# Routing weights of the first expert layer spread by DMA from DRAM, with the routing moved forward by three chunks

**Trace summary.** How to read it: one execution, slowest core, us unless ns; L and a number is a source line. 1 busy time by engine, 2 the same in 40 slices (tenths; PEclk the granted TensorE clock), 3 DMA queues, 4 the chain that set the end, 5 groups by cost and what they waited for, 6 DMA issues and landing times.

```text
span 1278.3 us, 17034 instructions
## 1 busy us (share of the span) xinstructions
PE 1062.9 (83%) x4796; PEld 785.6 (61%) x4796; DVE 903.4 (71%) x2728; ACT 614.6 (48%) x1199; POOL 639.9 (50%) x583
## 2 busy tenths in 40 slices
PE   4999999978889999999765479999278863999990
PEld 3777777646666777777544267777156652777770
DVE  6888877868887887887544357777469863677774
ACT  4445444444444445444311046766256630666663
POOL 2555555533324555555457715655404675356661
PEclk9999999989998999999855579999689985999995
DMA  9940000000000000000001357674410114676736
GB/s 318 417 191 1 0 0 0 1 0 1 1 1 1 1 1 0 0 0 0 1 33 49 115 198 245 217 246 156 123 34 20 37 43 141 217 244 208 245 115 212
DMA packets 44855, 122.47 MB, mean 96 GB/s; under 512 B 8240, under 2 KB 21168, under 8 KB 38896
## 3 DMA queue, kind: packets, MB, share of 16 engines
q1 hardware_dynamic: 34800, 100.92, 22.2%
q0 software_dynamic: 9984, 20.73, 5.2%
HBM read 30.92 MB, written 42.27 MB: 57 GB/s over the span
## 4 chain that ended last, share of the span: by engine, by line
PE 35%; DVE 12%; POOL 11%; DMA 8%; issue 7%; ACT 6%; DVEq 0%; POOLq 0%; ACTq 0%; SPq 0%
PE bank L775 8%; PE bank L776 7%; PE bank L777 7%; DMA y_rows<-ysb,to_row 6%; POOL slot_rows L489 6%; POOL y_rows L509 5%; PE bank L781 3%; PE bank L838 2%; DVE lo L1756 1%; PE bank L1021 1%; ACT work L653 1%; DVE xn L1217 1%; DMA y_pairs<-y_rows 1%; DVE work L1464 1%; PE bank L1116 1%
## 5 line engine op out<-in xcount | busy, mean ns | idle before, releaser
L454 POOL TENSOR_TENSOR lo<-work,hi 128x512 fp32r<-128x512 f32 (+1 forms) x176 | 226.1, 1284 | 234.3 <-ACT hi L584 234.2
L509 POOL DMA_INDIRECT y_rows<-ysb,to_row x184 | 186.4, 1013 | 162.1 <-DVE ysb L1725 118.2
L584 ACT ACTIVATE hi<-work 128x512 fp32r<-128x512 f32 (+1 forms) x176 | 111.1, 631 | 115.5 <-DVE work L1415 115.2
L775 PE MATMUL bank<-xh,w_high 128*128 128x512 f32 (+1 forms) x352 | 155.8, 443 | 1.7 <-ACT work L590 1.5
L489 POOL DMA_INDIRECT slot_rows<-row,pos x128 | 125.1, 977 | 60.3 <-issue 34.6
L590 ACT ACTIVATE work<-bank 128x512 f32<-128x512 f32 (+1 forms) x176 | 102.7, 593 | 107.3 <-PE bank L777 107.3
L1400 DVE TENSOR_TENSOR work<-work,bank 128x512 f32<-128x512 f32 (+1 forms) x176 | 120.1, 683 | 47.1 <-ACT work L590 38.8
L1756 DVE TENSOR_TENSOR lo<-work,hi 128x512 fp32r<-128x512 f32 x184 | 126.8, 691 | 21.8 <-ACT hi L655 18.1
L776 PE MATMUL bank<-xl,w_high 128*128 128x512 f32 (+1 forms) x352 | 140.0, 398 | 0.0
L777 PE MATMUL bank<-xh,w_low 128*128 128x512 f32 (+1 forms) x352 | 140.0, 398 | 0.0
L653 ACT ACTIVATE work<-bank,staged 128x512 f32<-128x512 f32 x184 | 129.6, 705 | 8.4 <-PE bank L777 8.1
(11 more groups left out here) (220 smaller groups left out, 2367.3 us busy)
## 6 DMA issues: line engine op xcount, KB each, us to landing
staged<-experts SPq DMA_DIRECT2D x46, 1028.0 KB, 5.0
slot_rows<-row SPq DMA_DIRECT2D x1, 19008.0 KB, 51.5
xg<-slot_rows SPq DMA_DIRECT2D x46, 264.0 KB, 4.0
y_pairs<-y_rows SPq DMA_DIRECT2D x16, 512.0 KB, 5.1
experts_raw<-w_all SPq DMA_DIRECT2D x2, 2048.0 KB, 14.0
y_rows<-ysb,to_row POOLq DMA_INDIRECT x184, 2.4
w_raw<-w_all SPq DMA_DIRECT2D x4, 520.0 KB, 7.4
slot_rows<-row,pos POOLq DMA_INDIRECT x128, 2.3
```

The costliest lines, as they stand in the source:

```text
L454: nc.gpsimd.tensor_tensor(lo[0:M, n, :], work[0:M, 1, n, :], hi[0:M, n, :].bitcast(F32), ALU.subtract).then_inc(s_ul, 1)
L509: nc.gpsimd.indirect_dma_start(y_rows[:], bass.IndirectOffsetOnAxis(to_row[:, t % 4, b:b + 1], 0), ysb[:, t % 2, b, :], None).then_inc(m_s ...
L584: A(hi[0:M, n, :], work[0:M, 1, n, :], ACT.Copy).then_inc(s_uh, 1)
L775: MM(dst, w_hi, x_hi, start=start, stop=False)
```

**Timings so far.**

| what | value |
|---|---|
| time, median of 3 runs | 1282.54 us (1281.3 to 1282.67) |
| profiled execution: its time, and its span | 1280.07 us, 1278.3 us |
| TensorE, matmul busy, share of the span | 1062.9 us, 83% |
| VectorE / ScalarE / GpSimd busy | 903.4 / 614.6 / 639.9 us |
| in 100 to 160 us (60 us): TensorE / VectorE / ScalarE / GpSimd busy | 60.00 / 49.40 / 28.22 / 33.23 us |
| in 100 to 160 us: granted TensorE clock, share of DMA time | 1.00, 0.00 |
| VectorE multiplies by the routing weight with 128 rows (10 in a group), 400 to 620 us | 73, mean 683 ns: 10 in 30.1 us |
| GpSimd low part (L454) | x176, mean 1284 ns |

**Reference program.**

```python
logits = x @ gate_w.T
rw, sel = top_k(softmax(logits), 2)
rw = rw / rw.sum(axis=-1, keepdims=True)
combine = zeros((N, 16)).at[arange(N)[:, None], sel].set(rw)
g, h = split(einsum('nd,edf->nef', x, w_gate_up), 2, axis=-1)
expert_out = einsum('nef,efd,ne->nd', silu(g) * h, w_down, combine)
shared = silu(x @ s_gate.T) * (x @ s_up.T) @ s_down.T * sigmoid(x @ shared_gate_w.T)
# whole model: x += 0.5*L0_ffn; x += L0_attn; x += 0.5*L0_ffn; x += 0.5*L1_ffn; x += L1_attn; x += 0.5*L1_ffn
```

**Patch.** The selector matmuls `spread0` go. SyncE writes the 17 rows of routing weights of a group to a small DRAM array, waits for the write, and reads each row back broadcast over 64 partitions, two transfers of 128 KB for a chunk, into a ring of three buffers in SBUF; VectorE multiplies by these. The weights are no longer split into a high and a low part. Transposes, logits and routing of the next group come two or three chunks sooner and use the freed PSUM banks. The zeroing of `slot_rows` (19 MB, one transfer) becomes 24 transfers, issued between the groups of the first stage, and the loads of the second layer's weights come behind the transfers of the first group.

```diff
+EMPTY = 24
...
+CB_RING = 3
...
+    comb_rows = nc.dram_tensor("comb_rows", (2 * (E0 + 1), GTOK), F32)
...
+        spread = sb("spread", [P, CB_RING, GTOK])
+        sel_raw = sb("sel_raw", [64, P])
+        sel = sb("sel", [64, P], F32R)
...
-        combT = sb("combT", [64, 2, GTOK], F32R)
+        combT = sb("combT", [E0 + 1, 2, GTOK])
...
-        cm = sb("cm", [P, TILES, P], F32R)
+        cm = sb("cm", [P, TILES, E0 + 1])
...
+            def spread_group(g, f):
+                r, p = GROUPS * f + g, g % 2
+                rows_of = comb_rows[p * (E0 + 1):(p + 1) * (E0 + 1), :]
+                sp.wait_ge(s_ct, r + 1)
+                sp.dma_start(rows_of, combT[:, p, :]).then_inc(s_cw[p], 16)
+                sp.wait_ge(s_cw[p], 16 * (r // 2 + 1))
+                for k in range(PAIRS + 1):
+                    if k >= CB_RING:
+                        sp.wait_ge(s_u, r * N0 + k - CB_RING + 1)
+                    elif r:
+                        sp.wait_ge(s_u, r * N0 if k == CB_RING - 1 else (r - 1) * N0 + PAIRS - 1 + k)
+                    for h in (0, 1):
+                        e = min(2 * k + h, E0)
+                        sp.dma_start(spread[h * F0:(h + 1) * F0, k % CB_RING, :], rows_of[e:e + 1, :].broadcast_to([F0, GTOK]))\
+                            .then_inc(s_cb[k % CB_RING], 16)
+
+            spread_group(0, 0)
             sp.dma_start(experts_raw[:, :, H1:2 * H1], w1_in.rearrange("p (e c) -> p e c", e=E1)).then_inc(s_raw1, 16)
             sp.dma_start(experts_raw[:, :, 3 * H1:4 * H1], w2_in.rearrange("p (e c) -> p e c", e=E1)).then_inc(s_raw2, 16)
             sp.dma_start(experts[:, :, 4 * H1:].bitcast(F32), bias_in).then_inc(s_tail, 16)
             sp.dma_start(ids[:], ids_in).then_inc(s_ids, 16)
             sp.wait_ge(s_row0, 1)
-            zeros = row[:].rearrange("p b j c -> p (b j c)").unsqueeze(1).broadcast_to([P, SLOT_ROWS // P // (ROW_RING * TILES), ROW_RING * TILES * ROW])
-            sp.dma_start(slot_rows[:].rearrange("(p n a) c -> p n (a c)", p=P, a=ROW_RING * TILES // BLOCKS), zeros).then_inc(s_zero, 16)
+            zeros = row[:].rearrange("p b j c -> p (b j c)")
+            empty = slot_rows[:].rearrange("(p n a) c -> p n (a c)", p=P, a=ROW_RING * TILES // BLOCKS)
+            for g in range(1, GROUPS):
+                spread_group(g, 0)
+                for n in range(g - 1, EMPTY, GROUPS - 1):
+                    sp.dma_start(empty[:, n, :], zeros).then_inc(s_zero, 16)
+            for g in range(GROUPS):
+                spread_group(g, 1)
...
-                    if k == 7 and nxt:
+                    if k == 5 and nxt:
                         route_exp(nxt[2])
-                    if k == 1 and nxt:
+                    if k == 0 and nxt:
                         power(s_ve, s_rstd, m + 1, 1 - p)
...
-                A(combT[:, p, :], RB[0:64, :], ACT.Copy).then_inc(s_ct, 1)
+                A(combT[:, p, :], src[0:E0 + 1, :], ACT.Copy).then_inc(s_ct, 1)
...
-                    if nxt and k == 4:
-                        take_xT(mn, pn)
-                    if nxt and k == 10:
-                        take_comb(r0, rn, mn, pn)
+                    if nxt and k == 2:
+                        take_xT(mn, pn, FT)
+                    if nxt and k == 8:
+                        take_comb(r0, rn, mn, pn, CT)
...
-                transpose4(RB, lambda j: cm[:, j, :].bitcast(F32)).then_inc(s["combT"], 1)
+                transpose4(dst, lambda j: cm[:, j, :], E0 + 1).then_inc(s["combT"], 1)
...
-            def spread0(m, r, p, k):
-
-                if k >= N0:
-                    return spread0(m + 1, r + 1, 1 - p, k - N0)
-                if k > PAIRS:
-                    return
-                if k == 0:
-                    pe.wait_ge(s_ct, m + 1)
-                if k >= 2:
-                    pe.wait_ge(s_u, r * N0 + k - 1)
-                elif not is_first(r):
-                    pe.wait_ge(s_u, (r - 1) * N0 + PAIRS if k == 0 else r * N0)
-                MM(CB2[(p + k) % 2][:], sel[:, k, :], combT[:, p, :], start=True, stop=True).then_inc(s_cb, 1)
...
-                    if k + 1 < N0:
-                        spread0(m, r, p, k + 1)
                     if k + 2 < N0 + last:
                         up0(m, r, p, k + 2)
-                    if k + 1 == N0 and last:
-                        spread0(m, r, p, N0)
                     if k:
                         down0(r, p, k - 1)
                     elif not is_first(g):
                         down0(r - 1, 1 - p, N0 - 1)
                     if k == 1 and not is_first(g):
                         out_T(s_yT, r)
-                    if nxt and k == 2:
-                        pe.wait_ge(s_xo, m + 1)
-                        front_T(mn, pn)
-                    if nxt and k == 4:
-                        logits0(mn, rn, pn)
-                    if nxt and k == 9:
-                        comb_T(r0, rn)
+                    if nxt and k == 1:
+                        front_T(mn, pn, FT)
+                    if nxt and k == 3:
+                        logits0(mn, rn, pn, FT)
+                    if nxt and k == 7:
+                        comb_T(r0, rn, CT)
...
-                ch.mark(V.tensor_scalar(cm[:, :, 0:w], src, 0.5, None, ALU.mult))
-                yield
-                ch.need()
-                V.scalar_tensor_tensor(cm[:, :, LO:LO + w], src, 0.5, cm[:, :, 0:w].bitcast(F32), ALU.mult,
-                                       ALU.subtract).then_inc(s["comb"], 1)
-
-            def route0(ch, r):
-                yield from route_max(ch, r0, r, E0, E0 + 1)
+                V.tensor_scalar(cm[:], src, 0.5, None, ALU.mult).then_inc(s["comb"], 1)
+                yield
+
+            def route0(ch, r, src=RB):
+                yield from route_max(ch, r0, r, E0, E0 + 1, src)
...
-                        if k == 2:
+                        if k == 1:
                             norm_of(mn, gn, pn)
-                        if k >= 6:
-                            some(routing, 2)
+                        if k >= 4:
+                            some(routing, 3)
                     if to == 0 and 6 <= k < N0 - 1:
...
-                    dve.wait_ge(s_cb, r * (PAIRS + 1) + min(k, PAIRS) + 1)
+                    kc = min(k, PAIRS)
+                    dve.wait_ge(s_cb[kc % CB_RING], 16 * 2 * ((PAIRS + 1) // CB_RING * r + kc // CB_RING + 1))
                     dve.wait_ge(s_t, r * N0 + k + 1)
                     if soon0(p, k) and not (isinstance(g, int) and g == 0 and k < 3):
                         dve.wait_ge(s_ul, r * N0 + k - 2)
-                    V.tensor_tensor(U, S, CB2[(p + min(k, PAIRS)) % 2][0:M, :], ALU.mult).then_inc(s_u, 1)
+                    V.tensor_tensor(U, S, spread[0:M, kc % CB_RING, :], ALU.mult).then_inc(s_u, 1)
                     if nxt and k == 0:
                         all_of(ahead)
                     if k == 2 and (not isinstance(g, int) or g > 0):
                         add_out(g - 1, m)
-                    if nxt and k == 4:
-                        split(mn, pn)
-                    if nxt and k >= 5:
-                        some(routing, 2)
-                    if nxt and k == 9:
+                    if nxt and k == 2:
+                        split(mn, pn, FT)
+                    if nxt and k >= 3:
+                        some(routing, 3)
+                    if nxt and k == 6:
                         all_of(routing)
...
-K0C = 18
+K0C = 17
...
```

More of the change, by code:

```diff
@@ L153, in program @@
             pass
-        with nc.sbuf_tensor("sel_raw", [64, PAIRS + 2, P], F32) as sel_raw:
-            pass
-        sel = sb("sel", [64, PAIRS + 2, P], F32R)
+        spread = sb("spread", [P, CB_RING, GTOK])
+        sel_raw = sb("sel_raw", [64, P])
+        sel = sb("sel", [64, P], F32R)
         xn = sb("xn", [P, 2, TILES, D])
@@ L198, in program @@
         Y0, CB, TB, RB = bank[4], bank[5], bank[6], bank[6]
-        CB2 = [bank[5], bank[7]]
+        FT, CT = bank[5], bank[7]
         def cst(name, rows=P):
@@ L227, in program @@
         s_up, s_silu, s_t, s_u, s_uh, s_ul, s_dn = (sem("s0_" + n) for n in ("up", "silu", "gated", "scaled", "high", "low", "down"))
-        s_gate, s_cb = sem("s0_gate"), sem("s0_comb_bc")
+        s_gate = sem("s0_gate")
+        s_cw = [sem(f"s0_comb_rows_written{p}") for p in (0, 1)]
+        s_cb = [sem(f"s0_comb_spread{b}") for b in range(CB_RING)]
         s_row0, s_zero = sem("s_row_ring_zero"), sem("s_slot_rows_zero")
@@ L495, in route_rows @@
             def route_rows():
-                pool.wait_ge(s_zero, 16)
+                pool.wait_ge(s_zero, 16 * EMPTY)
                 route_power(0)
@@ L545, in w0_high, with take_xT, take_comb @@
                 A(w0h[:, part], w0raw[:, part], ACT.Copy).then_inc(s_wh, 1)
-            def take_xT(m, p):
+            def take_xT(m, p, src=TB):
                 act.wait_ge(s_T, m + 1)
-                A(xT[:, p, :], TB[:], ACT.Copy)
-                A(xh[:, p, :], TB[:], ACT.Copy).then_inc(s_xh, 1)
```

(46 more changed lines are left out.)

**Estimate beforehand.** TensorE bounds the kernel before, VectorE and GpSimd come next; 42 us saved over 16 groups less about 17 us of latency leaves 25 us: 1257 us, 8 times in 10 between 1222 and 1300.

**After the run.** Slower: a run takes 4.4% more time than it did.

The changed kernel takes 1336.84 us (median of 4 runs, 1332.82 to 1340.44), against 1281.92 us before (1278.92 to 1282.67). The ratio is 1.0438, with a 95% interval of 1.0411 to 1.0466: slower by 55 us.

What follows compares the result with a forecast made beforehand.

Steps and rivals of the forecast that it cites:

- The selectors: Nine selector matmuls in a group on TensorE: up to 5.9 us, so TensorE alone would need some 24.2 us.
- a group takes 27.5 us: Forecast time of a group after the change, against 30.1 us before: 2.6 us saved, 42 us over 16 groups.
- The exclusion: VectorE's multiply with both operands in SBUF and GpSimd's low part run one after the other: 0.68 + 1.28 us.
- 1.96 us a chunk: Multiply on VectorE plus low part on GpSimd, one after the other, in each chunk.
- these 21.6 us a group: Multiply and low part one after the other, 1.96 us of each chunk, taken over a group.
- norm and routing: Further work in each group, estimated at about 4 us more than the 21.6 us of multiply and low part.
- imperfect packing: Allowance in each group that brought the forecast group time to 27.5 us; 1.9 us.
- Latency: Waits for transfers at stage starts, in the first stage's second group and from zeroing: together about 17 us given back.
- the second group: First stage's second group waits behind 4 MB of weight loads that start late in the first group: some 10 us.
- each start: Both stages start with a write and a read through DRAM: about 3 us each.
- the zeroing: 51.5 us in all, spread over seven groups ahead of their weights: may add a few us.
- The strongest way to the other side: Each multiply waits for the low part before it: 2.8 us a chunk, 31 us a group, about 1314 us; slower overall 0.24.

**Why the prediction was wrong.**

**The main cause** is the new order of the routing, and the prediction's sum had no term for it. In the kernel before, with only this order changed (steps in the chunk of the logits instead of the next, three in a half chunk instead of two, and the exponentials, transposes and copy of the weights that follow one chunk sooner), the time rose from 1280.5 to 1331.0 us, or by 4.0%; the whole change cost 4.4%. In the changed kernel, a gentler order (the steps one chunk later and two at a time, and what follows one chunk later) brought the time down to 1293.9 us, 1.3% over the kernel before, with all else of the change in place. So adding the order to the old kernel and taking it out of the new one agree: it is worth 3 to 4%.

The shares don't add up to the loss. In the changed kernel the order gave back 3.1%, leaving out the transfers of the weights 1.8%, and a multiply with a PSUM operand 1.1%, together more than 4.4%; how they overlap, and how much the removed matmuls give on the other side, no run separates.

By the diff, the routing came forward by more than its input: the logits only one chunk sooner (4 to 3), the first steps that read them two (5 to 3). So the steps now start in the logits' own chunk.

How it works is in the trace. VectorE does its operations in the order of the program. When a routing step comes up whose input isn't there, the multiplies of the next chunk stand behind it, and with them ScalarE, GpSimd and TensorE, which depend on them. VectorE of the changed kernel stands 1.62 us for the exponentials and 1.3 to 2.0 us for the logits in each of the 14 groups with routing. The Trainium skill ("PSUM — Partial Sum Buffer", section "Engine vs sequencer instructions") calls the queues of ScalarE, VectorE and GpSimd strict FIFO; the trace agrees: a multiply whose first operand was being made at 509.46 us started at 512.71, right behind the step that had waited 1.62 us.

Point by point:

- *The selectors hold up to 5.9 us of a group's TensorE time, and TensorE would no longer be the limit.* Half right. TensorE was no longer the limit, busy for 127.94 us of 475 to 630 us instead of 154.37. In the stretch at the end of the second stage that has no routing in it, the changed kernel took 21.35 us instead of 23.7, so something is gained. In a group with routing nothing of it arrived: a group took 33.1 us instead of 30.5, and even with the gentler order 31.0.
- *The multiply with two SBUF operands and the low part exclude each other; with norm and routing a group takes 27.5 us, 42 us saved.* The exclusion was right, the sum made of it was not. The multiply's mean rose from 683 to 891 ns, and in the changed kernel with a PSUM operand it was 686 ns again. The forecast of 1.96 us a chunk for multiply and low part is close to the 2.0 us a chunk of the last group, which has no next group to route. **The step that failed** is what was put on top of these 21.6 us a group: about 4 us for norm and routing and 1.9 us for imperfect packing. A group with norm and routing took 33.1 us, some 11 us more than eleven chunks of 2.0 us, and with the gentler order 31.0 us, still some 9 us more. VectorE's work besides a chunk's two multiplies, put at about 4 us, filled 8.0 us of such a group (40.2 us in five groups, 468.07 to 633.40 us). And the sum holds no wait of an engine in its queue for an input that another engine hasn't made: by the waits above, about 3.5 us a group. The two come to 11.5 us, close to the 11, though some of it can overlap. The exclusion itself cost less than that: in the kernel before, an SBUF operand alone cost 7.6 us; in the changed kernel a PSUM operand gave back 1.1%, some 14 us, and with the gentler order some 0.8%. The Trainium skill ("SBUF — State Buffer", section "Who interferes with whom") has the same exclusion, for a VectorE operation with two SBUF inputs against a GpSimd operation that reads SBUF; the trace agrees with it, a multiply of 1.37 us ending 0.55 us after the low part that it met.
- *Latency gives back about 17 us: 10 for the second group behind the weight loads, 3 at each start, a few for the zeroing.* About right in sum and at the two starts, too high for the second group. Leaving out the transfers of the routing weights gave back 1.8%, some 23 us; VectorE waited 3.25 us for them at the first start, 5.04 us in the second group and 2.94 us at the second stage's start. No run leaves out the zeroing.
- *The strongest way to the other side: each multiply waits for the low part before it (lockstep), 2.8 us a chunk, 1314 us.* The right side by the wrong mechanism. In the kernel before, the SBUF operand alone did not bring it about, and without routing the changed kernel started eleven of these multiplies from 660.06 to 680.26 us, 2.0 us a chunk and not 2.8.

Together: the 5.9 us of the selectors were taken as room in TensorE, when the room that counted was that of VectorE's queue. The diff showed the forward move in several places, and the trace before already showed VectorE standing up to 2.3 us in each group for the logits, hidden behind a TensorE that was busy throughout; the prediction read neither as a cost.

**What stays open.** No run separates the earlier start from the three steps at a time, nor either from the earlier exponentials. And with the gentler order and the PSUM operand together the kernel took 1286.05 us, still 0.5% over the kernel before, with 144 matmuls less: in its slowest execution, the one traced, VectorE waited for the transfers (2.0 us a group), for ScalarE and for the logits, and TensorE's granted clock was 0.94 instead of 1.00, but no run took these away one by one.

**What to carry to other kernels.**

Side work that is threaded through a pipelined loop has its price where its inputs come from: before moving a step earlier, follow its input through the queues of the engines that make it, and count what stands behind the step that waits. When a change both removes work and moves work, price the move by itself; here it cost 50.5 us alone, and the removal did not pay for it. Taking work off the busiest engine yielded here only down to the next chain of hand-overs, which the sum of busy times did not show.

**What the runs showed of the hardware.**

- The exclusion of VectorE and GpSimd on SBUF operands is large in the duration of a single operation and small in the whole: 683 to 918 ns for a 128x512 multiply, and 0.55% of the kernel's time as long as TensorE was the limit.
- GpSimd's power of a 128x8 tile took 1.64 us, more than its subtraction of a 128x512 tile (1.29 us): the small operand made no short wait.
- TensorE's busy share says less than the count of its matmuls: in 155 us of the kernel before it was busy for 154.37 us with 640 matmuls at a granted clock of 1.00, and with only the order of the routing changed for 147.99 us with 583 at 0.95. That is 4% less busy time and 9% fewer matmuls.
